# Filler products in further waits of TensorE, wider gate products and padded low-rank factors in a four-block metaformer kernel

### Which function is being tuned?

```python
x = x + L0_conv(ln(x))   # dilated local attention ("near"), 3x3 windows, three dilations
x = x + L0_ffn(ln(x))    # top-1 of 3 experts, picked for each image
x = x + L1_conv(ln(x))   # Fourier mixer: rfft2, two block products, irfft2
x = x + L1_ffn(ln(x))    # top-2 of 8 experts with a capacity ("f1")
x = x + L2_conv(ln(x))   # full attention with relative positions, LoRA on qkv
x = x + L2_ffn(ln(x))    # top-2 of 8 experts, no capacity ("f2")
x = x + L3_conv(ln(x))   # full attention, factored update of q and v
x = x + L3_ffn(ln(x))    # top-1 of 3 experts, picked for each image
```

```python
qkv = x @ w_qkv.T + b_qkv + x @ lora_A.T @ lora_B.T            # rank 12
u = x @ FacTu_w; new_q = u @ q_facts_w @ FacTv_w; new_v = u @ v_facts_w @ FacTv_w   # rank 16
```

### What was edited?

The gate products of the routed stages write 128 columns instead of 8: the gate's weights are repeated 16 times, and each tile's surplus columns are overwritten by the next tiles. The low-rank factors lie in tiles of 128 partitions, whose spare rows are set to zero by six memsets at the start. Fillers come to nine more places of TensorE's queue: four that both attentions run (behind the queries, ahead of the core, ahead of the last turn, behind the core), the end of near attention, the way back of the Fourier mixer, two at the slots of f1 and one at the rows of f2; the top-1 stage ahead of which the low-rank products run has 8 fillers instead of 14, and f2's end has 44 instead of 40.

```diff
@@ -191,12 +191,12 @@
         self.lowrank_ps = net.sem("prep_lowrank_psum")
         self.l3_mid = net.sem("prep_l3_mid")
         self.added = net.sem("prep_lowrank_added")
-        self.lora_a = sb("lora_a", [12, D])
-        self.lora_b = sb("lora_b", [12, 3 * D])
-        self.fac_u = sb("fac_u", [16, D])
-        self.fac_qv = sb("fac_qv", [16, 2, 16])
-        self.fac_v = sb("fac_v", [16, 2, D])
-        self.fac_mid = sb("fac_mid", [16, 2, D])
+        self.lora_a = sb("lora_a", [P, D])
+        self.lora_b = sb("lora_b", [P, 3 * D])
+        self.fac_u = sb("fac_u", [P, D])
+        self.fac_qv = sb("fac_qv", [P, 2, 16])
+        self.fac_v = sb("fac_v", [P, 2, D])
+        self.fac_mid = sb("fac_mid", [P, 2, D])
 
         def weights(m):
             yield m.w[:, :, :], d[m.tag + "_w"].rearrange("(k p) f -> p k f", p=HC)
@@ -216,9 +216,9 @@
         self.first.append((net.ident[:, :], d["ident"]))
         self.second = [*weights(l0), (near.gather[:, :, :], d["near_gather"]), (near.spread[:, :, :], d["near_spread"])]
         self.third = [
-            (self.lora_a[:, :], d["lora_a"]), (self.lora_b[:, :], d["lora_bt"]),
-            (self.fac_u[:, :], d["fac_ut"]), (self.fac_v[:, :, :], d["fac_v"]),
-            (self.fac_qv[:, 0, :], d["fac_qt"]), (self.fac_qv[:, 1, :], d["fac_vt"]),
+            (self.lora_a[0:12, :], d["lora_a"]), (self.lora_b[0:12, :], d["lora_bt"]),
+            (self.fac_u[0:16, :], d["fac_ut"]), (self.fac_v[0:16, :, :], d["fac_v"]),
+            (self.fac_qv[0:16, 0, :], d["fac_qt"]), (self.fac_qv[0:16, 1, :], d["fac_vt"]),
             (net.rel_pick[:, :], d["rel_pick"]), (net.head_mask[:, :], d["head_mask"]), (net.onehot_dram, d["onehot"]), *weights(l2), *weights(l3), *fourier.loads(d),
         ]
 
@@ -250,7 +250,7 @@
                 dve.tensor_tensor(w, ps[0:HC, 1 + 2 * k + piece, 0:288], w, ALU.add).then_inc(self.added, 1)
         dve.wait_ge(done, 6)
         for n in range(2):
-            dve.tensor_copy(self.fac_mid[:, n, :], ps[0:16, 5, D * n:D * (n + 1)]).then_inc(self.l3_mid, 1)
+            dve.tensor_copy(self.fac_mid[0:16, n, :], ps[0:16, 5, D * n:D * (n + 1)]).then_inc(self.l3_mid, 1)
         for k in range(2):
             for n in range(2):
                 dve.wait_ge(done, 8 + 2 * k)
@@ -277,6 +277,9 @@
             dve.memset(net.eps[:, 0:1], 1e-6)
             dve.memset(net.eps[:, 1:2], 1e-5)
             dve.memset(net.ones[:, :], 1.0)
+            for padded in (prep.lora_a[:, :], prep.lora_b[:, :], prep.fac_u[:, :], prep.fac_qv[:, :, :], prep.fac_v[:, :, :],
+                           prep.fac_mid[:, :, :]):
+                dve.memset(padded, 0.0)
             dve.memset(net.v_stage[:, :, :, :], 0.0).then_inc(prep.own, 1)
             dve.wait_ge(prep.own, 1)
             dve.memset(net.v_stage[:, :, :, HD:HD + 1], 1.0)
@@ -302,10 +305,17 @@
 BEFORE_ROUNDS = 9
 BEFORE_MARKS = 17
 BEFORE_EXPERT = 8
-BEFORE_WEIGHTS = 14, 34
+BEFORE_WEIGHTS = 8, 34
+BEHIND_NEAR = 7
+BEHIND_QUERIES = 4
+BEFORE_CORE = 17
+BEFORE_TURN, BEHIND_CORE = 4, 3
+BEFORE_ROWS = 5
+BEFORE_SLOTS, BEHIND_SLOTS = 3, 3
+BEFORE_BACK = 4
 BEHIND_OUTPUT = 7
 BEFORE_SPECTRUM = 14
-BEHIND_EXPERTS = 37, 40
+BEHIND_EXPERTS = 37, 44
 
 
 class Norm:
@@ -391,10 +401,12 @@
         if q == 0:
             pe.wait_ge(gate.loaded, DMA * len(gate.loads))
         pe.wait_ge(self.x_chan_ready, 2 * q + 2)
+        copies = P // E_MOE
         for t in (2 * q, 2 * q + 1):
+            out = net.psum[:, 7, E_MOE * t:E_MOE * (t + copies)].rearrange("p (u e) -> p u e", e=E_MOE)
             for k in range(2):
-                ins = pe.matmul(net.psum[:, 7, E_MOE * t:E_MOE * (t + 1)], net.x_chan[:, k, P * t:P * (t + 1)],
-                                gate.w[:, k, :], start=(k == 0), stop=(k == 1))
+                ins = pe.matmul(out, net.x_chan[:, k, P * t:P * (t + 1)],
+                                gate.w[:, k:k + 1, :].to_broadcast([HC, copies, E_MOE]), start=(k == 0), stop=(k == 1))
         if q == PAIRS_OF_TILES - 1:
             ins.then_inc(self.gate_ps, 1)
 
@@ -585,6 +597,7 @@
 
         for b in range(4):
             channels(0, b // 2, b % 2, b)
+        keep_busy(net, pe, BEHIND_QUERIES, bank=4)
         pe.wait_ge(q_sb, 4)
         for kind in range(2):
             if kind == 1:
@@ -608,6 +621,7 @@
                     ins = pe.matmul(ps[:, 2 + b, D * (t % 2):D * (t % 2 + 1)], net.x_chan[:, k, P * t:P * (t + 1)],
                                     m.w[:, k, 2 * D:3 * D], start=(k == 0), stop=(k == 1))
             ins.then_inc(v_ps, 1)
+        keep_busy(net, pe, BEFORE_CORE, bank=0)
 
     def project_scalar(act):
         for b in range(4):
@@ -822,7 +836,9 @@
             score(last - 1, PAIRS - 1)
             turn(IMGS * GROUPS - 2)
             mix_quad(IMGS - 1, GROUPS - 1)
+            keep_busy(net, pe, BEFORE_TURN, bank=0)
             turn(IMGS * GROUPS - 1)
+            keep_busy(net, pe, BEHIND_CORE, bank=0)
 
         @block.scalar
         def _(act):
@@ -1169,6 +1185,7 @@
                     turn_out(*units[w - 3][0:2])
                 if w == 5:
                     total(1)
+            keep_busy(net, pe, BEHIND_NEAR, bank=2)
 
         @block.scalar
         def _(act):
@@ -1480,6 +1497,8 @@
                           f.spec_turn[:, n, :, :].rearrange("p r b -> p (r b)"), start=False, stop=True).then_inc(mid_ps, 1)
 
             pe.wait_ge(own, 1)
+            pe.wait_ge(mid_sb, 2)
+            keep_busy(net, pe, BEFORE_BACK, bank=0)
             for n in range(8):
                 i, part = n // 2, n % 2
                 pe.wait_ge(mid_sb, 16)
@@ -2037,6 +2056,7 @@
                     for k, size in enumerate((P, D2 + EXTRA)):
                         pe.matmul(ps[0:size, 2 * (t % 3) + k, 0:E_MOE * CAPACITY], net.x_norm[:, t, P * k:P * k + size],
                                   x.spread[:, t % 2, :, :].rearrange("p e c -> p (e c)"), start=True, stop=True).then_inc(spread_ps, 1)
+                keep_busy(net, pe, BEFORE_SLOTS, bank=7)
                 pe.wait_ge(spread_act, TILES)
                 pe.wait_ge(spread_dve, TILES)
                 for e in range(E_MOE):
@@ -2045,6 +2065,7 @@
                         ins = pe.transpose(ps[0:size, 0, EXTRA * (CHUNKS * e + c):EXTRA * (CHUNKS * e + c + 1)], of_slots,
                                            net.ident[D2:D2 + EXTRA, D2:D2 + EXTRA])
                 ins.then_inc(extra_ps, 1)
+                keep_busy(net, pe, BEHIND_SLOTS, bank=7)
             else:
                 keep_busy(net, pe, BEFORE_ROUNDS)
                 pe.wait_ge(counted, 1)
@@ -2085,6 +2106,8 @@
                 if turn_next and isinstance(e, int) and e + 1 < PICKED_BY_PRODUCT:
                     pick_rows(r, e + 1)
                 elif turn_next:
+                    if isinstance(e, int) and e + 1 == PICKED_BY_PRODUCT:
+                        keep_busy(net, pe, BEFORE_ROWS, bank=0)
                     turn_rows(r, e + 1, 1 - b)
                 pe.wait_ge(y_sb, START + 2 * n)
                 pe.wait_ge(w2_loaded[b], pair(r, e, b) * (W2_LOADS * DMA) + W2_LOADS * DMA)
```

### What did one profiled run look like?

How to read it: one execution, slowest core, us unless ns; L and a number is a source line. 1 busy time by engine, 2 the same in 40 slices (tenths; PEclk the granted TensorE clock), 3 DMA queues, 4 the chain that set the end, 5 groups by cost and what they waited for, 6 DMA issues and landing times. The chain is left out here.

```text
span 736.0 us, 13187 instructions
## 1 busy us (share of the span) xinstructions
PE 676.3 (92%) x4510; PEld 584.9 (79%) x4510; DVE 372.2 (51%) x872; ACT 276.2 (38%) x563; POOL 203.7 (28%) x209
## 2 busy tenths in 40 slices
PE   4998889999989999999699999999999969898997
PEld 2566879978959999967577789899998557677886
DVE  6764530263462443357688575443435668675111
ACT  4311322351234445244445533335441525454312
POOL 3833000040002334420553106544441226330000
PEclk9999889999999999999899999999999989999999
DMA  3702153260073565337986117688633597640542
GB/s 101 166 12 49 27 127 95 60 161 1 1 193 101 136 161 134 44 70 199 234 222 130 17 53 217 166 186 205 163 41 60 140 232 217 153 85 1 140 114 70
DMA packets 90506, 86.17 MB, mean 117 GB/s; under 512 B 21633, under 2 KB 78484, under 8 KB 90440
## 3 DMA queue, kind: packets, MB, share of 16 engines
q1 hardware_dynamic: 78920, 69.90, 37.1%
q0 software_dynamic: 10240, 14.64, 10.3%
q10 hardware_dynamic: 1296, 0.98, 0.6%
HBM read 61.02 MB, written 24.60 MB: 116 GB/s over the span
## 5 line engine op out<-in xcount | busy, mean ns | idle before, releaser
L2410 POOL DMA_INDIRECT sum_scratch<-area,f_row_index x48 | 73.6, 1533 | 163.9 <-DVE area L2337 142.9
L2097 PE MATMUL psum<-w,area 128*112 128x192 f32 (+1 forms) x576 | 96.2, 326 | 0.0
L2097 PEld LDWEIGHTS psum<-w,area 128*112 128x112 f32 (+1 forms) x576 | 93.5, 184 | 0.0
L295 PE MATMUL psum<-ident 128*128 128x128 f32 x624 | 80.9, 287 | 2.8 <-PEq L1331 1.3
L295 PEld LDWEIGHTS psum<-ident 128*128 128x128 f32 x624 | 76.9, 202 | 4.9 <-issue 3.5
L865 DVE TENSOR_REDUCE neg_max<-psum 128x4 f32<-128x1024 f32 x48 | 58.6, 1221 | 20.2 <-PE psum L765 19.8
L2203 DVE TENSOR_TENSOR q_parts<-w,q_parts 128x1536 fp32r<-128x1536 f32 x16 | 28.1, 1758 | 78.8 <-ACT q_parts L2136 78.7
L913 POOL TENSOR_TENSOR shift<-ident,neg_max 128x256 fp32r<-128x256 f32 x48 | 37.8, 786 | 69.4 <-DVE neg_max L865 61.8
L777 PE MATMUL psum<-q_parts,k_parts 128*128 128x256 f32 x192 | 53.8, 311 | 0.4
L765 PE MATMUL psum<-k_parts,q_parts 128*128 128x256 f32 x192 | 36.4, 315 | 18.2 <-DMA k_parts<-k_scratch 12.3
L778 PE MATMUL psum<-shift,ones_r 128*128 128x256 f32 x192 | 49.6, 289 | 0.0
(11 more groups left out here) (267 smaller groups left out, 1374.5 us busy)
## 6 DMA issues: line engine op xcount, KB each, us to landing
w<-in_f_w_dram SPq DMA_DIRECT2D x32, 576.0 KB, 4.6
w<-in_f_w_dram SPq DMA_DIRECT2D x16, 384.0 KB, 5.2
w<-in_f_w_dram SPq DMA_DIRECT2D x32, 192.0 KB, 5.6
q_parts<-q_scratch SPq DMA_DIRECT2D x32, 192.0 KB, 3.7
q_scratch<-area SPq DMA_DIRECT2D x18, 192.0 KB, 2.8
q_parts<-q_scratch SPq DMA_DIRECT2D x32, 96.0 KB, 2.9
k_parts<-k_scratch SPq DMA_DIRECT2D x42, 64.0 KB, 3.5
sorted_scratch<-zeros POOLq DMA_DIRECT2D x1, 2412.0 KB, 15.1
```

Source lines behind the costliest of these rows:

```text
L295: pe.matmul(net.psum[:, bank, 0:P], net.ident[:, :], net.ident[:, :], start=True, stop=True)
L2097: ins = pe.matmul(out, x.hidden[:, fc, R * c:R * (c + 1)], net.w2[:, b, fc, :], start=(fc == 0), stop=(fc == FCH - 1))
L2410: pool.indirect_dma_start(net.sum_dram[:, :], bass.IndirectOffsetOnAxis(ap=row_index[0:size, b, c:c + 1], axis=0), x.y[0:size, b, c, :], N ...
```

### What were the times without the change?

| stretch (us) | stage there | granted clock |
|---|---|---|
| 72-80, 80-88 | near attention's end, its output projection | 0.73, 0.85 |
| 96-104, 104-112 | first top-1: low-rank products, first weights | 0.72, 0.85 |
| 200-208 | behind the Fourier mixer: count of f1 | 0.79 |
| 216-224, 224-232 | f1: slots, first expert | 0.90, 0.89 |
| 352-360 | L2 attention's core begins | 0.57 |
| 432-440 | count of f2 | 0.79 |
| 600-608 | L3 attention's core begins | 0.58 |
| 632-640 | inside L3 attention's core | 0.79 |

### Did it help?

New time over old: 0.9871, so faster.

The changed kernel takes 727.04 us (median of 4 runs, 725.48 to 727.78), the kernel before beside it 736.27 us; the ratio is 0.9871, 95% interval 0.9836 to 0.9905. The profiled execution's span is 725.6 us, 10.4 us under that of the kernel before, so the pair of traces shows a little more than the medians. Mean granted clock: 0.995 after, 0.971 before.

A forecast was written before the change was run, and what follows sets the result against it. The kernel was taken as bound by TensorE (92% busy) in most stages, losing time at half clock. Terms 2.3 + 2.8 + 2.6 + 1.2 - 1.5 = 7.4 us gave 729.4 us, range 723.5 to 735 us.

The forecast's parts named there:

- four kinds of waits: Gains at near attention's output projection 2.3 us, first top-1 2.8, both attention cores 2.6, f1's slots and two counts 1.2.
- Low-rank products ahead of the top-1's first weights: First top-1 stage: products at full clock with 8 fillers start the expert up to 4 us earlier; counted 2.8 us.
- Attention cores: Start of each core: seventeen fillers fill the 4.34 us wait for keys, avoiding half clock; 1.3 us each, 2.6 in all.
- Output projection of near attention: Seven fillers in the 1.91 us wait ahead keep the clock: 3 us prize, three chances in four, so 2.3 us.
- Slots of f1 and the two counts: Fillers at f1's slots and the two counts may give 1.2 us.
- What fillers cost: Fillers outlasting short waits (turns and queries of both attentions, Fourier, f2) cost 1.5 us; wide gates and memsets next to nothing.
- The other side: Clock falls in the same stages or a little later, while fillers outlast waits by some 3 us: 740 us; slower given 0.05.

The follow-up runs named there:

- the three large parts: The change cut to near attention's seven end fillers, padded low-rank factors with 8 fillers, and 17 fillers ahead of both cores: 728.23 us, ratio 0.9890.

### Why was the prediction right, and where steps of it missed?

The main cause: the change takes TensorE's time at its lower clock level from 42 us to 7 us of an execution, and the span falls by 9.0 us with it (734.0 to 725.0 us, means of 17 and 4 runs that were not taken side by side), about 0.26 us for each us, net of what the added work costs. What shows that it is the clock, and not the order of the work: with the same number of fillers in the same new places, as long in the queue, but over 16 rows of the array instead of 128, the kernel took 737.61 us, 0.3% more than the kernel before (ratio 1.0029, 1.0002 to 1.0056), where the change takes 1.3% less (0.9871). Its time at the lower level was 29 us against the change's 7. The Trainium skill ("TensorE: Matmul & The Clock Gate", section "Terms") prices time at the reduced clock at that time x (1 - K/N), with half the pulses passed: by it 35 us fewer would be worth an estimated 17.5 us. The measurement is half of that. With the number of instructions kept, from thin fillers to whole ones, 22 us less at the lower level go with 10.4 us of span (735.4 to 725.0), 0.46 us each, which is near the Trainium skill's rule. That points to the cost of the added work, more than to the price of the clock, for the missing half.

**The time.** Forecast 729.4 us, between 723.5 and 735; measured 727.04 us. The sum was of gains behind four kinds of waits, 8.9 us, less what fillers cost, 1.5 us. The mechanism held, but the sum came near in part by luck: by the estimate further down, gains and costs were both put too small by a few us.

**Low-rank products ahead of the top-1's first weights.** The forecast was that they run thin and then slow, that 14 fillers outlast the weights, and that 2.8 us come back. This held. The first expert starts 2.90 us earlier counted from the first low-rank product. With the factors in 12 and 16 rows again and all else of the change kept, the last eight records take 2.87 us instead of 1.54, and 1.9 of the 2.9 us are lost. This part alone gave 732.50 us, ratio 0.9967. In the change 2.82 us of the gain reach the Fourier mixer; with the part alone, and a wait of 1.78 us for weights and a low stretch later in that stage, only 0.25 us did in the profiled execution (54.26 us from the first low-rank product to the mixer before, 54.01 there).

**Attention cores.** Forecast: 1.3 us for each of the two. The starts came out as said in the change's trace, scores at 0.71 us instead of 1.19. It is not always so: of eight core starts with whole fillers ahead three had a low stretch all the same, of 3.4 us, against 6.8 to 10.2 us at all eight without. The two cores shrank by 1.3 and 3.7 us in the pair of traces. With the 17 fillers taken out alone, the cores took 2.95 and 0.39 us longer again. Most of the 3.7 us of the second core was therefore not the fillers' in that comparison: the kernel before had a wait of 2.56 us for the second image's keys inside that core, with a low stretch behind it, and of three kernels without whole fillers ahead of the cores one showed such a wait again with its low stretch (1.66 us, thin fillers). So the second core's term can't be sized from one pair of traces.

**Output projection of near attention: a step that missed.** The prediction took each low stretch as the property of the wait ahead of it, and seven fillers there as worth 3 us when they hold the clock. The first half of the projection did fall from 5.49 to 2.87 us. But with those seven fillers taken out of the change, it stayed at 2.87 us in the profiled execution; the median of that kernel was 729.48 us, 2.4 us more than the change, over a spread from 726.80 to 735.57 us. Of the four traces without whole fillers at that place the projection was slow in two (5.49 us), half slow in one (4.55) and fast in one (2.87); in all four with whole fillers it was fast. The fillers shut a place where the clock may fall; they do not remove a loss that is there each time. A stretch at 38 to 44 us, in code on TensorE that no kernel changed, shows the same: full clock in the trace of before, 0.78, 0.50 and 0.87 in the one of the change. The two places go together: of the four traces without a fall at 38 to 44 us the projection was slow in the two without whole fillers and fast in the two with them, while the trace that kept it fast without fillers had lost the clock at 38 to 44 us. So that one trace does not show the fillers to be worth nothing. The Trainium skill ("TensorE: Matmul & The Clock Gate", section "What's actually happening") says that the chip's watch on TensorE is free-running and is not reset by a kernel's start, so that the point of transition varies from run to run. The traces agree that the point varies: four of eight had the stretch at 38 to 44 us.

**Slots of f1 and the two counts.** Forecast 1.2 us. In the traces 1.0 us came at f2's count, of which 0.6 us were lost again up to f2's first rows (6.23 us before, 6.82 after). At f1's count came 0.6 us and at f1's first expert 1.5 us; but 2.0 us were given back between the two, in the products that spread the tokens to slots: the low stretch had moved there (0.50 at 204 to 206 us). From the Fourier mixer to f1's first output the stretch fell by 0.2 us only. That the slots' fillers earn anything is not shown.

**What fillers cost: a term that looks too small.** Forecast 1.5 us. Seen directly: 0.21 us at the handover behind near attention (2.42 us from its last turn to the projection before, 2.63 after), and 0.47 us at the last turn of each attention (2.43 us from the turn before it, 2.90 after). The wait at f1's end and the stretch up to f2's later rows grew by 0.8 us each; what ends them is data and not a filler. At f1's end it was 1.06 to 1.66 us in four of the five traces with fillers at f1's slots (0.17 us in the one without the near fillers), and 0.16 to 0.39 us in the three without. Over the runs more is missing than these places show. With thin fillers the kernel took 737.61 us, with the padded low-rank factors alone 732.50 us, at nearly the same time at the lower level (29 and 32 us): thin fillers, wide gates and four more products at f2's end cost about 5 us there. For the whole change an estimate gives as much: at the 0.40 us for each us found among runs of the kernel before, 35 us less at the lower level would be worth 14 us, and 9.0 were measured. That the whole fillers cost the same 5 us, and where most of it lies, is not shown. Six memsets at the start and 128-column gate products cost nothing that these traces show: near attention's first product starts at 14.54 us in both, and the turns among the gate products keep their distance of 2.00 us. What the wide gates earn was not tried by themselves; with narrow ones and only the three large parts the kernel took 728.23 us, and f2's count kept its clock.

**The other side.** The strongest way to a slower kernel was put as a clock that falls all the same while the fillers outlast their waits, at 740 us. It did not come, but thin fillers are just this case, and 737.61 us is near its price.

### What carries over to other kernels?

List the stretches below full clock and what real work runs in them: that, and not the engine's idle time, is what a filler can earn. Make a filler a whole product: with 16 rows it filled the same waits and the kernel spent 29 us at the lower clock, with 128 rows 7 us. A real product over few rows can be padded to 128 at the same duration (eight records over 12 rows 2.17 us, over 128 rows 2.16). Count what the fillers cost as well: here an estimated 5 us of the 14 us that the clock gave back. Compare mean clock and span over several executions before a stretch is charged to its wait, because from one pair of traces a single place can look worth 3 us and, in the next, be as fast without the fillers.

### What did the runs show of the hardware?

An engine that has been busy can lose its clock. Ahead of L2's core, with thin fillers, TensorE worked from 346 to 350 us without a pause, 34 records of 16 rows among it; behind the first scores it stood for 1.32 us, waiting for VectorE, and went on at 0.50:

```profile
346.00:348.00 2.00, 2.00 (x15) 1.77 (x15) 0.55 (x2) 0.00 (x0) 0.63 (x2) 1.00 1.12 211
348.00:350.00 2.00, 2.00 (x20) 2.00 (x20) 0.29 (x1) 0.94 (x2) 0.00 (x0) 1.00 1.04 326
350.00:352.00 2.00, 1.74 (x15) 1.46 (x13) 1.94 (x4) 1.48 (x2) 0.00 (x0) 1.00 1.14 170
352.00:354.00 2.00, 0.68 (x3) 0.59 (x3) 1.65 (x2) 0.00 (x0) 0.47 (x1) 0.50 1.15 169
```

Columns are those of the windows further up. In the change the fillers went over 128 rows, the same pause of 1.32 us came behind the first scores, and the clock behind it was 1.00. The rows alone do not decide it: with the same whole fillers, in the kernel without the near fillers, the clock fell behind the second scores, and the next ones took 1.05 us instead of 0.71. Its timeline:

```profile
342.95 3.96 PE L298 MATMUL psum<-ident 128*128 128x128 f32 x34
...
349.21 0.75 PE L779 MATMUL psum<-k_parts,q_parts 128*128 128x256 f32 x4 [1.32 <-DVE neg_max L881]
...
351.57 1.05 PE L779 MATMUL psum<-k_parts,q_parts 128*128 128x256 f32 x4
```

There the low stretch was 3.4 us long, with thin fillers 6.8 us.
